# Two one-matrix mixture layers computed in rows in one stage, and a new order of key stores and packed-key loads

### What is the reference?

```python
# feed-forward layer 2: the two best experts of each row
probs = softmax(tokens @ router_w.T + router_b)
top_p, top_i = top_k(probs, 2)
w = top_p / (sum(top_p) + EPS)
y_all = einsum('nh,ehd->ned', x, expert_weights)
out = einsum('nk,nkh->nh', w, y_all at top_i) / clip(sum(w), EPS, None)
out = out * (1.0 + sum(w) * EPS)

# feed-forward layer 3: the best expert of each row, with a bias
probs = softmax(xt @ router_w + router_b)
out_all = einsum('th,ehd->ted', xt, expert_w) + expert_b[None]
y = max(probs) * (out_all at argmax(probs))

# attention layer 0: 16 heads of 8, with an attention bias and a mask
logits = einsum('bhqd,bhkd->bhqk', q, k) / sqrt(8) + clip(bias)
probs = softmax(where(mask == 0, -10000.0, logits))
```

### What was edited?

In the last two feed-forward layers, `route` and `experts` become one stage, `mixture`. For each tile of 112 rows TensorE multiplies the tile by all 8 expert matrices (two matmuls of 512 columns, into one of three PSUM buffers). For 11 of the 16 tiles VectorE scales the 1,024 values of each row by the row's weights and sums over the experts; for the other 5 ScalarE scales expert by expert and GpSimd adds. The layer's result is in rows, and is added to `x` with the gate there; the norm behind it no longer turns and adds anything. The expert biases of the last layer are a small product added to `x` apart. The expert matrices are loaded when the stage begins.

In the masked attention, the stores of key thirds 0 and 1 of sequence n + 2 are issued ahead of the loads of the second half of packed keys of n + 1, third 2 after three of those six loads, and the three context loads of n + 3 come behind all of them.

```diff
--- masked_attention, SyncE
-                    for i in range(3):
-                        if n + 1 < B:
-                            load_keys(n + 1, 1, (2 * i, 2 * i + 1))
-                        if n + 2 < B:
-                            store_keys(n + 2, i)
-                        if n + 3 < B:
+                    if n + 2 < B:
+                        store_keys(n + 2, 0)
+                        store_keys(n + 2, 1)
+                    if n + 1 < B:
+                        load_keys(n + 1, 1, (0, 1, 2))
+                    if n + 2 < B:
+                        store_keys(n + 2, 2)
+                    if n + 1 < B:
+                        load_keys(n + 1, 1, (3, 4, 5))
+                    if n + 3 < B:
+                        for i in range(3):
                             load_ctx(n + 3, i)
--- route + experts -> mixture (the chain from logits to cw is as it was)
+ACT_TILES = tuple(t for t in range(TILES) if t % 3 == 2)
+DVE_TILES = tuple(t for t in range(TILES) if t % 3 != 2)
...
+                sp.dma_start(we[:], w_experts.rearrange("e h d -> h e d")).then_inc(experts_in, 16)
...
-                for i in range(E * NQ):
-                    e, q = divmod(i, NQ)
...
-                        last = pe.matmul(pb[i % 4][:, (t % 4) * PAIR:(t % 4 + 1) * PAIR],
-                                         cw[:, t, e:e + 1].broadcast_to((PAIR, 128)),
-                                         g.ident[0:PAIR, 0:PAIR], start=True, stop=True)
...
+                for t in range(TILES):
+                    if t >= 3:
+                        if t - 3 in ACT_TILES:
+                            pe.wait_ge(parts_ready, ACT_TILES.index(t - 3) + 1)
+                        else:
+                            pe.wait_ge(scaled_ready, DVE_TILES.index(t - 3) + 1)
+                    for c in range(2):
+                        last = pe.matmul(py[t % 3][0:PAIR, c, :], g.xn_t[:, t * PAIR:(t + 1) * PAIR],
+                                         we[:, 4 * c:4 * c + 4, :].rearrange("p e d -> p (e d)"), start=True, stop=True)
+                    last.then_inc(y_ready, 1)
+                if b_experts is not None:
                     for q in range(NQ):
+                        wait(pe, x_steps, 2 * q)
                         for t in range(4 * q, 4 * q + 4):
+                            last = pe.transpose(pb[0:E, (t % 4) * PAIR:(t % 4 + 1) * PAIR], cw[:, t, :],
+                                                g.ident[0:PAIR, 0:PAIR])
                         last.then_inc(turned, 1)
+                        pe.wait_ge(cw_t_ready, q + 1)
+                        for t in range(4 * q, 4 * q + 4):
+                            last = pe.matmul(pb[0:PAIR, (t % 4) * D:(t % 4 + 1) * D], cw_t[:, t * PAIR:(t + 1) * PAIR],
+                                             be[:], start=True, stop=True)
+                        last.then_inc(bias_ready, 1)
...
+                for i, t in enumerate(ACT_TILES):
+                    act.wait_ge(y_ready, t + 1)
+                    wait(act, halved, i - 1)
+                    for e in range(E):
+                        last = act.activation(parts[:, i % 2, e, :], values(t)[:, e, :], ACT.Copy, scale=cw[:, t, e:e + 1])
+                    last.then_inc(parts_ready, 1)
...
+                for i, t in enumerate(DVE_TILES):
+                    dve.wait_ge(y_ready, t + 1)
+                    wait(dve, summed, i - 1)
+                    dve.tensor_tensor(scaled[:, i % 2, :, :], values(t),
+                                      cw[:, t, :].unsqueeze(2).broadcast_to((PAIR, E, D)), ALU.mult).then_inc(scaled_ready, 1)
+                    dve.wait_ge(scaled_ready, i + 1)
+                    dve.tensor_reduce(total[:, t, :], scaled[:, i % 2, :, :].rearrange("p e d -> p d e"), AX.X,
+                                      ALU.add).then_inc(summed, 1)
+                dve.wait_ge(summed, len(DVE_TILES))
                 for q in range(NQ):
...
+                    if b_experts is not None:
+                        dve.wait_ge(bias_ready, q + 1)
+                        dve.scalar_tensor_tensor(rows, pb[0:PAIR, :], g.gates[:, gate:gate + 1], rows,
+                                                 ALU.mult, ALU.add).then_inc(x_steps, 1)
+                        dve.wait_ge(x_steps, 2 * q + 1)
+                    dve.scalar_tensor_tensor(rows, total[:, 4 * q:4 * q + 4, :].rearrange("p t d -> p (t d)"),
+                                             g.gates[:, gate:gate + 1], rows, ALU.mult, ALU.add).then_inc(x_steps, 1)
```

More of the change, by code:

```diff
@@ L228, in _ @@
                 if out is not None:
-                    sp.wait_ge(x_ready, NQ)
+                    if gate is not None:
+                        sp.wait_ge(x_ready, NQ)
                     sp.dma_start(out.rearrange("(t p) d -> p t d", p=PAIR), g.x[:]).then_inc(stored, 16)
@@ L1562, in ffn0, with mixture @@
                          extra=dict(tensor=tensor, scalar=scalar, vector=vector, add=add))
-def route(nc, g, name, a, w_router, b_router, weigh, cw, cwb, cw_t=None):
+ACT_TILES = tuple(t for t in range(TILES) if t % 3 == 2)
+DVE_TILES = tuple(t for t in range(TILES) if t % 3 != 2)
+def mixture(nc, g, name, a, w_router, b_router, weigh, w_experts, gate, b_experts=None):
     r = scope(nc, name)
@@ L1570, in route @@
         wr, br, order = r.sb("wr", [D, E]), r.sb("br", [PAIR, E]), r.sb("order", [PAIR, E])
+        we, be = r.sb("we", [D, E, D]), r.sb("be", [E, D])
         shape = [PAIR, TILES, E]
-        p, t1, hot1, hot2 = (r.sb(n, shape) for n in ("p", "t1", "hot1", "hot2"))
+        p, t1, hot1, hot2, cw = (r.sb(n, shape) for n in ("p", "t1", "hot1", "hot2", "cw"))
         m1, m2, s1, s2 = (r.sb(n, [PAIR, TILES]) for n in ("m1", "m2", "s1", "s2"))
[L1574 to L1578, removed]
+        cw_t = r.sb("cw_t", [E, T])
+        scaled, parts = r.sb("scaled", [PAIR, 2, E, D]), r.sb("parts", [PAIR, 2, E, D])
+        halves = r.sb("halves", [PAIR, 2, E // 2, D])
+        total = r.sb("total", [PAIR, TILES, D])
+        pl, pb = r.ps("pl", [128, TILES, E]), r.ps("pb", [128, 512])
+        py = [r.ps(f"py{i}", [128, 2, 512]) for i in range(3)]
+        (loaded, experts_in, logits_ready, steps, arg_ready, exp_ready, cw_ready, y_ready, scaled_ready, summed, parts_ready,
+         halved, added, turned, cw_t_ready, bias_ready, x_steps) = (r.sem(n) for n in (
+             "loaded", "experts_in", "logits_ready", "steps", "arg_ready", "exp_ready", "cw_ready", "y_ready", "scaled_ready",
+             "summed", "parts_ready", "halved", "added", "turned", "cw_t_ready", "bias_ready", "x_steps"))
         wide = lambda t: t[:].unsqueeze(2).broadcast_to(tuple(shape))
+        values = lambda t: py[t % 3][0:PAIR, :, :].rearrange("p a (e d) -> p (a e) d", d=D)
         with nc.Block() as block:
@@ L1584, in _ @@
                 sp.dma_start(order[:], a["c_order"].partition_broadcast(PAIR)).then_inc(loaded, 16)
-                if b_router is not None:
-                    sp.dma_start(br[:], b_router.partition_broadcast(PAIR)).then_inc(loaded, 16)
+                sp.dma_start(br[:], b_router.partition_broadcast(PAIR)).then_inc(loaded, 16)
+                sp.dma_start(we[:], w_experts.rearrange("e h d -> h e d")).then_inc(experts_in, 16)
+                if b_experts is not None:
+                    sp.dma_start(be[:], b_experts).then_inc(experts_in, 16)
             @block.tensor
             def _(pe):
-                pe.wait_ge(loaded, 48 if b_router is not None else 32)
+                pe.wait_ge(loaded, 48)
                 for t in range(TILES):
@@ L1594, in _ @@
                 last.then_inc(logits_ready, 1)
-                pe.wait_ge(cw_ready, 1)
-                for i in range(E * NQ):
-                    e, q = divmod(i, NQ)
-                    if i >= 4:
-                        pe.wait_ge(act_used if i % 2 == 0 else dve_used, i // 2 - 1)
-                    for t in range(4 * q, 4 * q + 4):
-                        last = pe.matmul(pb[i % 4][:, (t % 4) * PAIR:(t % 4 + 1) * PAIR],
-                                         cw[:, t, e:e + 1].broadcast_to((PAIR, 128)),
-                                         g.ident[0:PAIR, 0:PAIR], start=True, stop=True)
-                    last.then_inc(spread, 1)
@@ L1607, in _ @@
-                if cw_t is not None:
+                pe.wait_ge(experts_in, 16 if b_experts is None else 32)
+                for t in range(TILES):
[8 more added lines that the diff above has]
+                    last.then_inc(y_ready, 1)
@@ L1608, in _ @@
+                if b_experts is not None:
                     for q in range(NQ):
-                        pe.wait_ge(act_used if q % 2 == 0 else dve_used, E * NQ // 2)
+                        wait(pe, x_steps, 2 * q)
                         for t in range(4 * q, 4 * q + 4):
-                            last = pe.transpose(pb[q][0:E, (t % 4) * PAIR:(t % 4 + 1) * PAIR],
-                                                cw[:, t, :], g.ident[0:PAIR, 0:PAIR])
```

(67 more changed lines are left out.)

### What did one profiled run look like?

How to read it: one execution, slowest core, us unless ns; L and a number is a source line. 1 busy time by engine, 2 the same in 40 slices (tenths; PEclk the granted TensorE clock), 3 DMA queues, 4 the chain that set the end, 5 groups by cost and what they waited for, 6 DMA issues and landing times. The chain is left out here.

```text
span 6261.3 us, 134129 instructions
## 1 busy us (share of the span) xinstructions
PE 5379.5 (86%) x51967; PEld 3896.8 (62%) x51967; DVE 4432.3 (71%) x9168; ACT 3198.4 (51%) x5984; POOL 1820.4 (29%) x1426
## 2 busy tenths in 40 slices
PE   2888889899569999989749999999999759999997
PEld 1777777777258888877724444444444437888786
DVE  6888888887257777763458777777777437777774
ACT  0666666666236666652224444444444216666662
POOL 4767676763022222211101111111111012222220
PEclk6899999999679999989969999999999769999998
DMA  4555555553167777742010000000000048888880
GB/s 110 120 125 122 124 123 121 124 119 82 37 123 139 139 140 139 140 87 103 26 33 15 15 15 15 18 17 15 15 15 5 7 94 159 159 161 160 158 151 10
DMA packets 368548, 545.59 MB, mean 87 GB/s; under 512 B 115780, under 2 KB 248006, under 8 KB 367606
## 3 DMA queue, kind: packets, MB, share of 16 engines
q1 hardware_dynamic: 365894, 533.81, 41.7%
q0 software_dynamic: 2048, 3.67, 0.2%
HBM read 413.45 MB, written 123.90 MB: 86 GB/s over the span
## 5 line engine op out<-in xcount | busy, mean ns | idle before, releaser
L652 DVE CUSTOM_DVE_ANT_0 attn_logits<-attn_scores,attn_shift 112x750 f32<-112x750 f32 x1024 | 945.0, 933 | 441.3 <-PE attn_scores L456 441.3
L568 ACT ACTIVATE attn_probs_t<-attn_pt 125x448 f32<-125x448 f32 x1536 | 831.0, 542 | 579.3 <-PE attn_pt L471 559.0
L471 PEld LDWEIGHTS attn_pt<-ident,attn_logits 112*125 112x125 f32 x6144 | 850.9, 188 | 178.6 <-issue 92.5
L471 PE MATMUL attn_pt<-ident,attn_logits 112*125 112x112 f32 x6144 | 920.1, 273 | 25.5 <-ACT attn_logits L559 24.4
L2264 PE MATMUL attn2k_pk<-attn_wk,attn2k_cn_t 128*125 128x512 f32 x1536 | 738.7, 603 | 53.3 <-ACT attn2k_cn_t L2335 36.8
L2275 PE MATMUL attn2k_pg<-attn2k_kn,attn2k_cn 125*128 125x512 f32 x1536 | 725.0, 594 | 6.1 <-ACT attn2k_gram L2343 3.9
L2430 DVE TENSOR_REDUCE attn2k_ss<-attn2k_sq 125x16 f32<-125x1024 f32 x384 | 466.9, 1216 | 256.9 <-ACT attn2k_sq L2372 256.9
L385 POOL CAST attn_k_parts<-xn_t 128x500 bf16<-128x500 f32 x192 | 199.5, 1039 | 1421.6 <-DVE xn_t L622 1421.6
L1159 ACT ACTIVATE attn_probs_t<-attn_pt 125x448 f32<-125x448 f32 x768 | 414.9, 541 | 309.9 <-PE attn_pt L1047 308.2
L2372 ACT ACTIVATE attn2k_sq<-attn2k_pk 125x1024 f32<-125x1024 f32 x384 | 391.9, 1021 | 324.9 <-PE attn2k_pk L2264 324.8
L2264 PEld LDWEIGHTS attn2k_pk<-attn_wk,attn2k_cn_t 128*125 128x125 f32 x1536 | 273.1, 187 | 416.9 <-issue 321.0
(11 more groups left out here) (364 smaller groups left out, 10562.6 us busy)
## 6 DMA issues: line engine op xcount, KB each, us to landing
attn_k_packed<-k_scratch SPq DMA_DIRECT2D x384, 375.0 KB, 6.4
attn_k_packed<-k_scratch SPq DMA_DIRECT2D x384, 187.5 KB, 3.9
k_scratch<-attn_k_parts SPq DMA_DIRECT2D x64, 1125.0 KB, 7.4
attn_ctx_t<-in_ctx_t SPq DMA_DIRECT2D x64, 750.0 KB, 7.3
k_scratch<-attn_k_parts SPq DMA_DIRECT2D x96, 375.0 KB, 4.4
attn_ctx_t<-in_ctx_t SPq DMA_DIRECT2D x96, 250.0 KB, 5.2
attn2k_ctx<-in_ctx SPq DMA_DIRECT2D x32, 750.0 KB
attn_mask_in<-in_mask SPq DMA_DIRECT2D x192, 109.4 KB
```

Source lines behind the costliest of these rows:

```text
L471: last = pe.transpose(pt[(3 * at + t) % 2][0:KC, (c % 4) * PAIR:(c % 4 + 1) * PAIR], logits[:, at % 3, c * KC:(c + 1) * KC], g.ident[0:PAI ...
L568: act.activation(probs_t[0:KC, p // 4, 4 * t:4 * t + 4, (p % 4) * PAIR:(p % 4 + 1) * PAIR], pt[(3 * at + t) % 2][0:KC, 0:QUAD].rearrange(" ...
L652: dve.tensor_tensor_reduce(out=logits[:, at % 3, cols].rearrange("p (b k) -> p b k", b=2), in0=scores[h][0:PAIR, :, 0:QTR], in1=shift[:, n ...
```

### How long did it take before?

| | before |
|---|---|
| time, median of 3 | 6254.86 us |
| profiled execution, time | 6263.05 us |
| profiled execution, span | 6261.3 us |
| PE busy | 5379.5 us (86%) |
| DVE busy | 4432.3 us (71%) |
| ACT busy | 3198.4 us (51%) |
| POOL busy | 1820.4 us (29%) |
| q1 (data DMA) | 533.81 MB, 41.7% of 16 engines' span |

### Did it help?

The edit saved 1.6% of the run time.

The kernel after takes 6153.74 us (median of 4, 6152.64 to 6160.72) against 6257.38 us before (median of 4, 6254.10 to 6259.93). The ratio is 0.9837, with a 95% interval of 0.982 to 0.9854: 103.6 us less.

The account below looks back on a forecast made before the run. The prediction took VectorE to bound the new mixture stage, with TensorE close behind. From 6254.9 us it took off 33 (layer 3), 37 (layer 2) and 30 (masked attention) for 6155 us, 6126 to 6189 in 8 of 10 cases.

Parts of the forecast that it names:

- 33 us for layer 3: Layer 3's mixture: forecast gain, from 79.8 us between routing weights and output before to 47 us.
- 37 us for layer 2: Layer 2's mixture: forecast gain, from about 72 us behind the routing weights before to some 35 us.
- 30 us for the masked attention: Masked attention: forecast gain from issuing key stores ahead of packed-key loads, 1 us in each of 30 sequences.
- Most of the 1.7 us should come back, 1 us in 30 sequences: Masked attention: VectorE's 1.7 us key-store wait per sequence mostly returns, taken as 1 us because TensorE and ScalarE are full.
- One multiply (1.22 us) and one reduction (1.22 us): Mixture stage: VectorE's passes for each of 11 tiles, 26.8 us together, some 29 with waits.
- 35 us behind the routing weights: Layer 2's mixture: forecast length after the weights, including a slow start and four adds to x.
- the 3 us set aside for a slow start: Mixture stage: allowance of about 3 us for a slow start, within layer 2's some 35 us.
- 47 us in layer 3: Layer 3's mixture: forecast length after the weights, with the biases' turn, copy, product and add chained in four rounds.
- What bounds the new stage is VectorE, TensorE close behind: Mixture stage: VectorE needs 26.8 us, some 29 with waits; TensorE's matmuls at most 31 us, partly ahead of the weights.
- The way to end slower: Masked attention: later packed-key and context loads miss their use, 4 us in each of 32 sequences, about 6313 us; slower 0.02.

### Why was the prediction right in its sum and uneven in its terms?

The forecast was 6155 us, and 6153.74 us was measured. It was put together from 33 us for layer 3, 37 us for layer 2 and 30 us for the masked attention. The traces give 27.6, 33.5 and 43.6 us: 100 against 104.7. The mixtures gave 9 us less than forecast and the attention 14 us more; that these errors nearly cancelled is luck. Some 6 us more lie in stages whose code is the same, and the kernel before measured 6257.4 us, where the forecast started from 6254.9.

**The main cause of the measured outcome.** Two causes lie in stages behind one another. In the mixtures, spreading the weights by 256 small matmuls, the barrier and late load of the expert matrices, and turning the result back were all on the path with no other stage beside them. The stretch behind the weights went from 71.1 to 37.6 us in layer 2 and from 79.8 to 52.2 us in layer 3; with this part alone the kernel took 6199.5 us against 6255.4. How the gain divides among the spreading, the barrier, the late load and the turning was not tried one by one. In the masked attention one DMA issue stood in the wrong place of SyncE's queue: the store of key third 0 sat behind packed-key loads that wait for scores, and VectorE waited for that store, 1.7 us in each sequence. Moving only this store took the kernel to 6212.1 us and ended the masked attention at 1573.9 us instead of 1617.8, as the whole change does (1574.2).

**"Most of the 1.7 us should come back, 1 us in 30 sequences": too small.** 43.6 us came back, 1.45 us in each of 30 sequences (28 successive ones in the middle took 42.8 us on average, before 44.4). The direction and the wait were right; the step counted VectorE's wait, discounted it because TensorE and ScalarE were taken to be full (from 200 to 1400 us TensorE was busy 89% of the time, ScalarE only 65%), and left out TensorE's clock. The wait lengthened a pause of TensorE from 3.0 to 3.8 us in each sequence, so about half of the 1.6 us reached TensorE. Behind the pause of the kernel before TensorE always came back at its lower clock level: four transposes took 1.02 us, before it 0.59. In the kernel after only 8 of 28 sequences have that slow spell in full; they take 43.5 to 43.9 us, the others 42.3 to 42.5, and before it was 44.2 to 44.6. So about 0.7 us of a sequence's gain is the wait and, in most sequences, about 1.2 us more is clock. The kernel before with 16 extra transposes in TensorE's pause, and the wait left whole, agrees: the masked attention became 22.7 us shorter, about half of the 43.6 us, and the granted clock (as a share of its upper level) rose from 0.92 to 0.97. The split is approximate, since the extra transposes also occupy TensorE. Why the clock falls in some sequences of the kernel after and not in others stays open.

**"One multiply (1.22 us) and one reduction (1.22 us)": the reduction was mis-sized.** The multiply took 1.21 us, the reduction 1.92. The model was a reduction that reads its values next to each other; the new one reads with a stride of 512 bytes. Laid out so that it reads in order it took 1.22 us, and the multiply, now writing with a stride, 2.00. Over 11 tiles that is 7.7 us in each layer. Layer 2 still came within 3 us of its forecast of 35 us behind the routing weights (34.0 us of tiles, 2.7 us of adds, and 37.6 us to the next norm), as the 3 us set aside for a slow start were not needed: three tiles lay ready when the weights came. It gained 33.5 us instead of 37.

**"47 us in layer 3": 52.2.** The tiles took 34.1 us, where 32 had been allowed with waits and a slow start; the bias chain and adds took 17.4 us, where some 15 were left for them; and 0.8 us passed before the output's DMA issue. Each round of the chain is a turn, a copy, a product and two adds in a row, 5.3 us, and TensorE is mostly idle in it: the product takes 2.04 us there and took 1.12 us in the first round, which ran beside the tiles at the higher clock.

**"What bounds the new stage is VectorE, TensorE close behind": held.** VectorE is not idle between its first and its last tile. With 8 instead of 11 of the 16 tiles on it, TensorE became the bound and the stretch from the first multiply to the first add to x took 3.3 us less in layer 3.

**The way to end slower, packed-key and context loads that come too late:** no such wait appears in the traces. The context loads go out 15 us behind the first key store, and the next keys still find them there.

### What carries over to other kernels?

In a queue that issues in one order, look at what each issue's waits hold up behind it: a store that frees a buffer belongs ahead of loads that aren't needed for a while, and moving one such issue gained 43 us here. A wait on another engine is to be priced together with the pause it lengthens on TensorE, since what TensorE does behind a pause can run at half its clock: here that was worth about as much as the wait itself. Before a pass of VectorE is priced by another of the same size, compare the strides (1.92 against 1.22 us here); turning the layout round only moves the cost when the other pass then has the stride.

### What did the runs show that was not expected?

TensorE's granted clock is not only a matter of the code. Layer 0's feed-forward, the same in every kernel here, had these stretches (start and end us, span, busy us and instructions of PE, PEld, DVE, ACT, POOL, then granted clock as a share of the upper level, DMA share, GB/s), in the kernel before, in the kernel after, and in the kernel after with every second tile of the mixtures, not every third, on ScalarE and GpSimd:

```profile
1617.00:1677.00 60.00, 58.32 (x117) 19.01 (x115) 1.87 (x3) 23.76 (x42) 0.00 (x0) 0.85 0.00 0
```

```profile
1574.00:1631.00 57.00, 55.19 (x114) 17.91 (x112) 1.96 (x4) 23.23 (x42) 0.00 (x0) 0.89 0.00 0
```

```profile
1572.00:1649.00 77.00, 74.80 (x116) 23.84 (x115) 2.35 (x4) 23.73 (x42) 0.00 (x0) 0.66 0.00 0
```

Nearly the same number of instructions takes 57 us at a clock of 0.89 and 76 us (in a stretch of 77) at 0.66, while TensorE is busy 97% of the time in all three; and the kernel after and the last one have the same code up to layer 2, so that what differs lies in the execution. The four executions of that last kernel lie between 6143.9 and 6166.2 us, and the profiled one is the slowest; that the others were faster in this stage is likely but not shown. So a difference of a few us in the total says little, and stages have to be compared in the trace. What decides the clock in this stage was not tried.

A sequence of the masked attention in the kernel after also has no single length: successive ones take 42.3 to 43.9 us, where they took 44.2 to 44.6 us before, and the granted clock over one lies between 1.00 and 0.93.
